# Graph network kernel: ScalarE takes B's one-hots and the end of C's block norm, transfers and one scaling move

**Trace summary.** How to read it: one execution, slowest core, us unless ns; L and a number is a source line. 1 busy time by engine, 2 the same in 40 slices (tenths; PEclk the granted TensorE clock), 3 DMA queues, 4 the chain that set the end, 5 groups by cost and what they waited for, 6 DMA issues and landing times. The chain is left out here.

```text
span 4762.2 us, 96046 instructions
## 1 busy us (share of the span) xinstructions
PE 3403.8 (71%) x16137; PEld 2469.3 (52%) x16137; DVE 3514.3 (74%) x9598; ACT 1459.8 (31%) x3623; POOL 3077.8 (65%) x2754
## 2 busy tenths in 40 slices
PE   4888888812999994555545656565899999657777
PEld 3444444411777773333334444443788888545556
DVE  6888888832999986877877888886677777556665
ACT  1222222200333220000005555554333333156666
POOL 2777777777777707888837777300888881077772
PEclk9777777755999997988888898988999999979999
DMA  1222222201555544555543444333344443334444
GB/s 41 90 94 85 91 93 85 85 11 44 159 159 159 160 136 116 147 142 143 145 122 105 125 126 124 111 103 100 99 126 124 126 125 109 101 92 123 121 121 116
DMA packets 536419, 533.48 MB, mean 112 GB/s; under 512 B 107794, under 2 KB 485906, under 8 KB 536340
## 3 DMA queue, kind: packets, MB, share of 16 engines
q1 hardware_dynamic: 255284, 252.16, 17.6%
q10 hardware_dynamic: 193248, 214.52, 12.8%
q0 software_dynamic: 87808, 66.01, 8.0%
HBM read 288.61 MB, written 243.70 MB: 112 GB/s over the span
## 5 line engine op out<-in xcount | busy, mean ns | idle before, releaser
L672 POOL DMA_INDIRECT far<-X,edges x784 | 836.2, 1067 | 509.2 <-POOLq L48 270.8
L672 POOL DMA_INDIRECT far<-Y,edges x784 | 919.5, 1173 | 357.3 <-issue 227.1
L672 POOL DMA_INDIRECT far<-H,edges x392 | 516.3, 1317 | 414.7 <-POOLq L48 295.4
L699 PE MATMUL B_ps_sum<-B_spread,B_place 128*128 128x256 f32 x1278 | 378.6, 440 | 312.2 <-issue 147.6
L152 POOL DMA_INDIRECT placed_dst<-load,row x392 | 401.7, 1025 | 189.6 <-issue 119.3
L699 PEld LDWEIGHTS B_ps_sum<-B_spread,B_place 128*128 128x128 f32 x1278 | 258.1, 216 | 432.6 <-issue 256.6
L152 POOL DMA_INDIRECT placed_src<-load,row x392 | 402.6, 1027 | 119.5 <-issue 119.5
L351 DVE SCALAR_TENSOR_TENSOR junk<-iota,blk,acc 128x208 f32<-128x208 f32 x784 | 333.5, 426 | 155.8 <-PE acc L213 133.7
L699 PE MATMUL A_ps_sum<-A_spread,A_place 128*128 128x260 f32 x1278 | 318.0, 385 | 155.3 <-DVE A_spread L870 154.2
L696 PE MATMUL C_ps_sum<-C_xb,ident 128*128 128x256 f32 x418 | 160.8, 470 | 356.2 <-DVE C_spread L870 229.7
L699 PE MATMUL C_ps_sum<-C_spread,C_place 128*128 128x256 f32 x1254 | 358.0, 429 | 0.0
(11 more groups left out here) (247 smaller groups left out, 7881.6 us busy)
## 6 DMA issues: line engine op xcount, KB each, us to landing
D_hb<-H SPq DMA_DIRECT2D x216, 128.0 KB
E_xb<-X SPq DMA_DIRECT2D x216, 128.0 KB
A_hb<-S SPq DMA_DIRECT2D x213, 128.0 KB
B_hb<-S SPq DMA_DIRECT2D x213, 128.0 KB
D_xb<-X SPq DMA_DIRECT2D x213, 128.0 KB
B_xb<-in_x SPq DMA_DIRECT2D x212, 128.0 KB
C_xb<-X SPq DMA_DIRECT2D x212, 128.0 KB
out_x<-E_agg ACTq DMA_DIRECT2D x210, 128.0 KB
```

What stands on the lines that cost most here:

```text
L672: nc.gpsimd.indirect_dma_start(out=far[:, c + 1, 0:D], out_offset=None, in_=io[rows_of][0:NB * BLK, :], in_offset=bass.IndirectOffsetOnAxi ...
L699: mm = nc.tensor.matmul(p[:, 0:sums], place[:, u, k, :], rows.rearrange("p c d -> p (c d)"), start=(k == 0 and not relational and not chai ...
```

**Timings so far.**

| | before |
|---|---|
| median of 3 runs | 4758.53 us (4751.5 to 4762.98) |
| profiled execution, its own time | 4764.02 us |
| its span | 4762.2 us |
| TensorE matmul busy | 3403.8 us (71%) |
| VectorE busy | 3514.3 us (74%) |
| GpSimd busy | 3077.8 us (65%) |
| ScalarE busy | 1459.8 us (31%) |
| first to last `ps_sum` matmul, A | 1165.3 to 1783.6 us |
| the same, B | 1811.9 to 2474.4 us |
| the same, C | 2513.9 to 3311.9 us |
| the same, D | 3358.9 to 4146.5 us |
| the same, E | 4195.8 to 4756.9 us |

**Task.**

```python
# x: 100000 nodes x 64; 50000 edges (src -> dst), dst sorted
h = relu(layernorm(x))
h1 = relu(h @ W_self0 + mean_over_edges(h)[dst] @ W_neigh0 + b0)      # places edges, tables Y0/S0; then A
h2 = relu(h1 @ W_self1 + mean_over_edges(h1)[dst] @ W_neigh1 + b1)    # end of A (tables Y1/S1), then B
x = x + h2                                                            # B writes X1
x = x + segment_sum(relu(layernorm(x))[a], b)                         # C writes X2, and H4 = relu(layernorm(X2))
x = x + relu(sum_r segment_sum(where(type == r, H4[src] @ W_r, 0), dst) + H4 @ self_w.T)   # D writes X3
x = x + segment_sum(relu(layernorm(x))[src] * edge_weight, dst)       # E writes out
```

**Modification.** There are seven edits. B's `place` is made by ScalarE (three `Abs` and one `Relu` per slot) and not by VectorE. The last step of C's block norm (`last`, relu and scaling by the inverse deviation) goes from one VectorE operation per two slots to eight ScalarE operations. The scaling of the gathered rows in C and E is split: ScalarE clips the rows in place, and VectorE multiplies the small table `hot` (8 x 4 per partition) by the inverse deviation, in place of the 8 x 64 rows. In A, the bias matmul comes last and writes only the 256 columns that have a bias. In D, `turn` and `evacuate` run seven slots ahead, not six. C's two block-norm stores go from ScalarE to SyncE, E's store goes from ScalarE to SyncE, and D's load of X from SyncE to ScalarE. C's `centre` waits for `normed` of the round before.

```diff
-BY_ACT = ("C", "E",)
+BY_ACT = ("B", "C", "E",)
@@ sync
+        by_scalar = tag in ("A", "B", "C")
             steps(sp, [*([(fetch_block(sp, h_of, hb, own_in, turn_out if relational else whole, relational), own_ahead)] if own else []),
-                       *([(fetch_block(x_of, xb, x_in, summed if chained else mixed, chained), x_ahead)] if x_of else []),
-                       *([(store(sp), 0)] if relational else [])])
+                       *([(fetch_block(sp, x_of, xb, x_in, summed if chained else mixed, chained), x_ahead)] if x_of and not relational else []),
+                       *([(store(sp), 2 if chained else 0)] if not by_scalar else []), *([(store_normed(sp), 0)] if norm else [])])
@@ tensor, product
-                nc.tensor.matmul(ps_mix[u % 2][:, :], keepers["ones3"][:, :], keepers[bias][:, :], start=True, stop=False, skip_group_check=True)
                 for j in range(2):
-                    mm = nc.tensor.matmul(ps_mix[u % 2][:, j * 256:(j + 1) * 256], turned[:, u % 2, j, :],
-                                          keepers[weights][:, :, :, :].rearrange("p c s d -> p (c s d)"), start=False, stop=(j == 1), skip_group_check=True)
+                    nc.tensor.matmul(ps_mix[u % 2][:, j * 256:(j + 1) * 256], turned[:, u % 2, j, :],
+                                     keepers[weights][:, :, :, :].rearrange("p c s d -> p (c s d)"), start=(j == 0), stop=False, skip_group_check=True)
+                mm = nc.tensor.matmul(ps_mix[u % 2][:, :].rearrange("p (c s d) -> p c s d", s=2, d=D)[:, :, 1, :], keepers["ones3"][:, :],
+                                      keepers[bias][:, :].rearrange("p (c s d) -> p c s d", s=2, d=D)[:, :, 1, :], start=False, stop=True, skip_group_check=True)
@@ tensor, D
-                steps(pe, [(transpose, 13, "pair"), (front, 5), (multiply, 12, "pair"), (turn, 6)])
+                steps(pe, [(transpose, 13, "pair"), (front, 5), (multiply, 12, "pair"), (turn, 7)])
@@ scalar
+            def last(n, u, r):
+                if u % 2 == 1:
+                    until(act, inverted[u // 2], r + 1)
...
+                    for w in (u - 1, u):
+                        for c in range(C):
+                            h = nc.scalar.activation(hn[:, w, c * D:(c + 1) * D], xc[:, w, c * D:(c + 1) * D], ACT.Relu, scale=st[:, 3, w, c:c + 1])
+                    h.then_inc(normed[u // 2], 1)
@@ scalar, edge_squares
+                nc.scalar.activation(rows, rows, ACT.Relu).then_inc(edge_clipped, 1)
@@ scalar, stages
-                steps(act, [(kinds_evacuate, 13, "pair"), (evacuate, 6), (receive, 12, "pair"), *([(placing, 7)] if by_act else [])])
+                steps(act, [(kinds_evacuate, 13, "pair"), (evacuate, 7), (receive, 12, "pair"), *([(placing, 7)] if by_act else []), (fetch_block(act, x_of, xb, x_in, mixed), 4)])
-                steps(act, [(root, 1), (squares, 2), (placing, 7), *of_edges, (store(act), 2), (store_normed(act), 0)])
+                steps(act, [(root, 1), (squares, 2), (last, 0), (placing, 7), *of_edges, (store(act), 2)])
@@ vector, edge_scale
-                v.scalar_tensor_tensor(out=rows, in0=rows, scalar=0.0, in1=edge_st[:, 0, 3, :].unsqueeze(2).to_broadcast([128, G, D]),
-                                       op0=ALU.max, op1=ALU.mult).then_inc(edge_scaled, 1)
+                picks = hot[:, bass.ds(g * G + 1, G), :]
+                v.tensor_tensor(picks, picks, edge_st[:, 0, 3, :].unsqueeze(2).to_broadcast([128, G, C]), ALU.mult).then_inc(edge_scaled, 1)
@@ vector, centre
                     until(dve, totalled[u // 2], r + 1)
+                    dve.sem_inc(taken, 1)
+                    until(dve, normed[u // 2], r)
@@ vector, last (taken away)
-                    v.scalar_tensor_tensor(out=cd2(hn, u), in0=cd2(xc, u), scalar=0.0, in1=wide2(3, u),
-                                           op0=ALU.max, op1=ALU.mult).then_inc(normed[u // 2], 1)
```

More of the change, by code:

```diff
@@ L556, in phase @@
         if edge_norm:
-            edge_total, edge_centred, edge_squared, edge_varied, edge_rooted, edge_inverse, edge_scaled = (
-                sem(q(n)) for n in ("edge_total", "edge_centred", "edge_squared", "edge_varied", "edge_rooted", "edge_inverse", "edge_scaled"))
+            edge_total, edge_centred, edge_squared, edge_clipped, edge_varied, edge_rooted, edge_inverse, edge_scaled = (
+                sem(q(n)) for n in ("edge_total", "edge_centred", "edge_squared", "edge_clipped", "edge_varied", "edge_rooted", "edge_inverse", "edge_scaled"))
         if degrees:
@@ L636, in store, with fetch_block, stage @@
             return stage
+        def fetch_block(eng, t, dst, arrived, used, first_only=False):
+            def stage(n, u, r):
+                b = eng.value_load(ids[0:1, 3 if first_only else 0, bass.ds(n, 1)], min_val=0, max_val=NB + U)
+                until(eng, used[u], r)
+                eng.dma_start(dst[:, u, :], view(io[t])[bass.ds(b, 1), :, :].rearrange("b p w -> (b p) w")).then_inc(arrived[u], 16)
+            return stage
         def store_normed(eng):
@@ L649, in _ @@
         def _(sp):
[L650 to L655, removed]
-            own_ahead, x_ahead = lead if relational else 5, 8 if chained else norm_lead + 3
-            steps(sp, [*([(fetch_block(h_of, hb, own_in, turn_out if relational else whole, relational), own_ahead)] if own else []),
-                       *([(fetch_block(x_of, xb, x_in, summed if chained else mixed, chained), x_ahead)] if x_of else []),
-                       *([(store(sp), 0)] if relational else [])])
-            if relational:
-                land(sp, stored, n_out, 0)
+            own_ahead, x_ahead = lead if relational else 5, 8 if chained else norm_lead + 3
+            steps(sp, [*([(fetch_block(sp, h_of, hb, own_in, turn_out if relational else whole, relational), own_ahead)] if own else []),
+                       *([(fetch_block(sp, x_of, xb, x_in, summed if chained else mixed, chained), x_ahead)] if x_of and not relational else []),
+                       *([(store(sp), 2 if chained else 0)] if not by_scalar else []), *([(store_normed(sp), 0)] if norm else [])])
+            if not by_scalar:
+                land(sp, stored, n_out, 2 if chained else 0)
+            if norm:
+                land(sp, h_stored, 1, 0)
             if own:
                 land(sp, own_in, 1, own_ahead)
-            if x_of:
+            if x_of and not relational:
                 land(sp, x_in, 1, x_ahead)
@@ L774, in root @@
                     nc.scalar.activation(st[:, 2, u - 1:u + 1, :], st[:, 1, u - 1:u + 1, :], ACT.Sqrt, bias=eps[:, :], scale=1.0 / D).then_inc(rooted[u // 2], 1)
+            def last(n, u, r):
+                if u % 2 == 1:
+                    until(act, inverted[u // 2], r + 1)
+                    act.sem_inc(taken, 1)
+                    until(act, h_stored[u - 1], r * 16)
+                    act.sem_inc(taken, 1)
+                    until(act, h_stored[u], r * 16)
+                    for w in (u - 1, u):
+                        for c in range(C):
+                            h = nc.scalar.activation(hn[:, w, c * D:(c + 1) * D], xc[:, w, c * D:(c + 1) * D], ACT.Relu, scale=st[:, 3, w, c:c + 1])
+                    h.then_inc(normed[u // 2], 1)
             def kinds_evacuate(m, u, r):
@@ L792, in edge_squares @@
                 until(act, edge_varied, g)
-                nc.scalar.activation(edge_sq[:, :, :], far[:, bass.ds(g * G + 1, G), 0:D], ACT.Square).then_inc(edge_squared, 1)
+                rows = far[:, bass.ds(g * G + 1, G), 0:D]
+                nc.scalar.activation(edge_sq[:, :, :], rows, ACT.Square).then_inc(edge_squared, 1)
+                until(act, edge_squared, g + 1)
+                act.sem_inc(taken, 1)
+                nc.scalar.activation(rows, rows, ACT.Relu).then_inc(edge_clipped, 1)
             def edge_root(g):
@@ L814, in _ @@
             if relational:
-                steps(act, [(kinds_evacuate, 13, "pair"), (evacuate, 6), (receive, 12, "pair"), *([(placing, 7)] if by_act else [])])
+                steps(act, [(kinds_evacuate, 13, "pair"), (evacuate, 7), (receive, 12, "pair"), *([(placing, 7)] if by_act else []), (fetch_block(act, x_of, xb, x_in, mixed), 4)])
+                land(act, x_in, 1, 4)
             elif norm:
-                steps(act, [(root, 1), (squares, 2), (placing, 7), *of_edges, (store(act), 2), (store_normed(act), 0)])
+                steps(act, [(root, 1), (squares, 2), (last, 0), (placing, 7), *of_edges, (store(act), 2)])
             elif bias:
                 steps(act, [(activate, 1), (evacuate, 2), *([(placing, 7)] if by_act else []), (store(act), 0)])
-            elif sage:
-                steps(act, [*([(placing, 7)] if by_act else []), (store(act), 0)])
-            else:
[L823 to L829, removed]
+            else:
+                steps(act, [*([(placing, 7)] if by_act else []), *of_edges, *([(store(act), 0)] if by_scalar else [])])
+            if by_scalar:
```

(10 more changed lines are left out.)

**After the run.** The kernel now needs 2.8% less time.

The changed kernel takes 4625.08 us (median of 4 runs, 4621.71 to 4627.63) against 4757.06 us for the kernel before (median of 4 runs; the fourth was added beside this one). The ratio is 0.9722, with a 95% interval from 0.9705 to 0.9739: 132 us less.

What follows compares the result with a forecast made beforehand. Phases run one after the other, bound by gathers in B and E, ScalarE in C, TensorE in A and D. Savings of 65 + 10 + 35 + 18 + 8 = 136 us give 4622 us, range 4550 to 4710 us.

Steps and rivals of the forecast that it cites:

- B: Phase B, paced by GpSimd's gathers: one-hots off VectorE shorten 392 gathers by 0.19 us each, 74 us, counted as 65.
- C: Phase C, paced by ScalarE: two stores leave, eight operations and half a clip come; 10 us less over 103 pairs.
- E: Phase E, paced by gathers: one large VectorE operation per group less gives 8 us.
- A: Phase A, paced by TensorE: half the bias matmul's columns go; VectorE is close behind, so 18 of 40 us counted.
- D: Phase D, paced by TensorE, which waits 52.6 us for the turned block: one slot more of lead takes 35 us.
- the two stores that left: In C, two of the four stores ScalarE issues per pair of slots leave, freeing about 2.1 us.
- the eight operations: In C, eight 64-column operations come to ScalarE, 0.26 us each: 2.1 us at most, nearer 1.7 from SBUF.
- The strongest way to the other side: In C, stores free only 0.4 us each, operations cost 313 ns, B's gathers stay long: about 4904 us; slower 0.07.

**Why the total was right and most of its steps were not.**

The forecast was 4622 us, the measured time 4625 us. That closeness is luck, owed to misses that cancel: two steps were far too low in what they gain, and two had the wrong sign.

**The main cause, B (forecast -65 us, measured -96).** The forecast said that gathers pace B, and that GpSimd is held up while VectorE reads two operands from SBUF. Both are shown. On the kernel before, ScalarE making B's one-hots, with nothing else changed, took B from 662.5 to 569.0 us and the kernel to 4666.4 us, 94 us less of the 132 of the whole change. In the changed kernel a VectorE operation of 548 ns with two SBUF operands, its output read by nobody, put in once per slot, brought the mean gather from 1057 back to 1266 ns and B to 656.7 us; one of 658 ns with one operand left them at 1015 ns and 561.8 us. The Trainium skill (SBUF — State Buffer, Who interferes with whom) says that a VectorE instruction with two SBUF inputs contends with a GpSimd instruction that reads SBUF, and that `tensor_reduce` on trn2 never does; these runs agree on both. The gathers of the kernel before show when it happens: of the 1053 that started while a VectorE operation with two SBUF operands was under way 944 took over 1.0 us, of the other 907 not one. The one-hots came straight after another such operation, and the 126 gathers of B that started under that one took 1.99 us (median), against 1.13 us for 57 in the changed kernel. Only the size was off: the forecast took C's 1100 ns as what a gather in B would reach, 0.19 us less each, and then rounded down to 65 us. C has long two-operand operations of its own, up to 0.70 us. The gathers of B came to 1057 ns, 0.23 us less, which is 91 us for 392 of them.

**D (forecast -35 us, measured -78).** The forecast took TensorE's idle 52.6 us before the sums as the whole prize of the longer lead, and gave the move of the load of X nothing. That failed twice. The 52.6 us count only the time in which TensorE stood still and not the 0.43 us per slot in which its weights could not be loaded ahead. And there was a second limit right behind the first: SyncE, with three transfers per slot, each with its register loads, has 3.68 us of issuing to do per slot, against 3.75 us that a slot took; with the lead alone it waited for nothing, and that was D's pace. So the lead alone takes D from 787.6 to 772.8 us and the moved load alone to 776.0 us, 15 and 12 us, the 12 all in the last 33 slots; together they take it to 709.6 us, 78 us. TensorE is then busy 394 of 400 us.

**C (forecast -10 us, measured +24).** ScalarE paces C, as forecast, and the two stores that left freed 2.1 us per pair of slots, as forecast. The term that was mis-sized is the eight operations: taken at 1.7 us because their source lies in SBUF, for which no row stood, they took 2.0 us, 0.25 us each, much like the 0.26 us of the ones from PSUM. With 0.3 us for the clip and 0.1 us more before the squares, ScalarE has 0.3 us more to do per pair: 8.01 us in place of 7.73 in the middle of the phase, which over 103 pairs makes 29 us, near C's loss of 24. What the forecast did not ask is what the step would have cost where it was. With the last step back on VectorE, as one operation of 0.69 us, C falls to 666.1 us and the kernel to 4467.2 us: the parts of the change beside it are worth 132 us in C (798.0 to 666.1), and the move of this step, with the wait of VectorE that came with it, costs 156 us. The parts worth 132 us (the moved stores, the split scaling) were not tried apart, nor was the wait.

**A (forecast -18 us, measured +16).** The forecast read A as paced by TensorE, and that was so: in the kernel before, the starts of its 13 matmuls per slot follow each other at distances that differ by 2 ns at most from slot to slot, 2.91 us in sum, which is what a slot takes. The prize was there too: with the new bias matmul (80.3 us before, 58.1 us now) the shortest distances add up to 2.74 us. The step that failed is the next one, that VectorE, close behind, would still let 18 us of it through. Something now holds a slot to 3.00 us, longer than TensorE ever needed, and TensorE stands idle 10 us of 300. With the bias matmul put back as it was, A returned from 634.5 to 618.6 us and the kernel went from 4625.1 to 4612.2 us, so the new bias matmul, narrower and last in place of first, is the cause. How it acts is only partly seen. VectorE's queue loads a register once per slot, which took 306 ns on average in A before, 437 ns with the new bias matmul (up to 725 ns), and 306 ns with it undone. Between the starts of VectorE's operations a slot grew by 0.09 us, and 0.08 of them lie at the spread and the short operation behind it, beside that load. So the load may be the link; that it paces the slot is not shown, and why it gets longer is open.

**E (forecast -8 us, measured -3).** Gathers pace most of it before and after: two per slot, with the 0.30 us between them, make 2.69 us before and 2.61 us after, and a slot takes 2.69 and 2.60 us in the middle. They went from 1042 to 1003 ns, and 140 slots there gained 13 us. The last 33 slots lost 12 us of it, 82 us in place of 70. With B's one-hots moved and nothing else changed these took 71 us, so the loss comes from other parts of the change; the split scaling and E's moved store were not tried alone, and which of them it is stays open.

**The strongest way to the other side** was that C's stores would free little. They freed what was counted, 2.1 us per pair, the eight operations took 2.0 us and not 2.5, and B's gathers did get shorter, so nothing came of it.

**What to carry to other kernels.**

Where GpSimd's indirect DMAs pace a stage, look at how long one takes while VectorE is idle and while it runs operations with two SBUF operands: here 0.94 us against up to 2.17 us. A gather pays when it starts under such an operation, and pays most when a second one follows at once. Taking one away can be worth far more than the engine's own time: B gained 94 us where VectorE had waited for gathers anyway. Before work moves to an engine that already paces the stage, price it on both engines: eight ScalarE operations of 2.0 us replaced one VectorE operation of 0.69 us and cost 156 us. And where two limits lie within a few per cent of each other, as TensorE's wait and SyncE's issuing did in D, lifting either one shows almost nothing, so a part of a change must not be judged by itself alone.

**What the runs showed of the hardware.**

- A gather of 128 rows takes 0.94 us of GpSimd at least and has a gap of 0.30 us before it. It is lengthened when a VectorE operation with two SBUF operands is under way at its start: 944 of 1053 such gathers in the kernel before took over 1.0 us, and where no other such operation followed at once, 407 of 408 ended 0.81 to 0.83 us after it. Of the 907 gathers that started while VectorE was idle, or under an operation with one operand in SBUF, none took over 0.97 us, whatever VectorE began later.
- Issuing a transfer is not cheap for the engine that does it. With the register load that it needs, SyncE took 1.17 us for each, with no wait, though the issue itself shows as 0.33 to 0.36 us; ScalarE got back 2.1 us when two stores left it.
- Eight ScalarE operations of 128 x 64 in a row took 2.0 us, 0.25 us each, while one of 128 x 512 takes 0.63 us: for an eighth of the elements the time is two fifths, so most of a short operation's time here is not its elements.
- A register load on VectorE's queue has a median of 304 to 310 ns in the stretches read of all phases, but in A of the changed kernel (1350 to 1650 us) its median was 390 ns and its largest 725 ns; SyncE's, 268 ns in A before, was 410 ns there. The Trainium skill (DMA: Bandwidth & Descriptors, Latency and other measured facts) gives a floor of about 600 ns for a `tensor_load`; the 304 to 310 ns measured here are half of that, and the measurement decides.
